# One arm of a branch in a fused adapter and feed-forward kernel: TensorE's unrolled products become a loop over the tiles

## What was changed

In the general arm, TensorE's products over the 11 tiles become a loop whose body is written once. For that all tiles are 128 wide: the last one's weights are filled up with zeros, `down_ps` is cleared by VectorE and every product is added onto it, and the loop waits for a count of one on three semaphores that it clears itself, so the high and low parts of h get semaphores of their own in that arm. The in-order arm's instructions are as before.

```diff
-                def h_low(m, h):
+                def h_low(m):
...
-                        h_low(m, 0)
+                        pool.wait_ge(general_h_hi_made, m + 1)
+                        pool.tensor_tensor(h_lo[:, 0], h_in[:, 0], h_hi[:, 0].bitcast(F32), ALU.subtract
+                                           ).then_inc(general_h_lo_made, 1)
...
+                    dve.memset(down_ps, 0.0)
                     for m in range(FT):
...
+                        if n < P:
+                            settle(dve.memset(general_w, 0.0))
+                            settle(dve.memset(general_d, 0.0))
...
-            def split_product(out, w_hi, w_lo, v_hi, v_lo, start, stop):
+            def split_product(out, w_hi, w_lo, v_hi, v_lo, start, stop, onto=False):
...
-                    for m in range(FT):
-                        n = width(m)
-                        pe.wait_ge(w_lo_made, m + 1)
+                    with pe.Fori(0, FT):
+                        pe.wait_ge(w_lo_made, 1)
+                        pe.sem_clear(w_lo_made)
                         for half in range(2):
                             for k in range(KT):
-                                at = (k * 2 + half) * n
-                                mm = split_product(gu_ps[0:n, half, :], gu_w[:, 0, at:at + n], gu_w[:, 1, at:at + n],
+                                part = slice((k * 2 + half) * P, (k * 2 + half + 1) * P)
+                                mm = split_product(gu_ps[:, half, :], gu_w[:, 0, part], gu_w[:, 1, part],
                                                    y_hi[:, k, :], y_lo[:, k, :], k == 0, k == KT - 1)
                             mm.then_inc(general_filled, 1)
-                        pe.wait_ge(dw_lo_made, m + 1)
-                        pe.wait_ge(h_lo_made, m + 1)
+                        pe.wait_ge(dw_lo_made, 1)
+                        pe.sem_clear(dw_lo_made)
+                        pe.wait_ge(general_h_lo_made, 1)
+                        pe.sem_clear(general_h_lo_made)
                         for j in range(KT):
                             part = slice(j * P, (j + 1) * P)
-                            mm = split_product(down_ps[:, j, :], d_w[0:n, 0, part], d_w[0:n, 1, part],
-                                               h_hi[0:n, m % H_SLOTS], h_lo[0:n, m % H_SLOTS], m == 0, m == FT - 1)
+                            mm = split_product(down_ps[:, j, :], d_w[:, 0, part], d_w[:, 1, part], h_hi[:, 0],
+                                               h_lo[:, 0], False, True, onto=True)
                         mm.then_inc(general_done, 1)
```

More of the change, by code:

```diff
@@ L200, in adaln_ffn @@
         w_scaled, w_hi_made, w_lo_made = sem("w_scaled"), sem("w_hi_made"), sem("w_lo_made")
-        general_filled, general_gated, general_h_made = (sem("general_filled"), sem("general_gated"),
-                                                         sem("general_h_made"))
+        general_filled, general_gated = sem("general_filled"), sem("general_gated")
+        general_h_made, general_h_hi_made, general_h_lo_made = (sem("general_h_made"), sem("general_h_hi_made"),
+                                                                sem("general_h_lo_made"))
         dw_scaled, dw_hi_made, dw_lo_made = sem("dw_scaled"), sem("dw_hi_made"), sem("dw_lo_made")
@@ L348, in h_high @@
                                        ).then_inc(h_hi_made, 1)
-                def h_low(m, h):
+                def h_low(m):
                     n = width(m)
                     pool.wait_ge(h_hi_made, m + 1)
-                    pool.tensor_tensor(h_lo[0:n, m % H_SLOTS], h_in[0:n, h],
+                    pool.tensor_tensor(h_lo[0:n, m % H_SLOTS], h_in[0:n, m % 2],
                                        h_hi[0:n, m % H_SLOTS].bitcast(F32), ALU.subtract).then_inc(h_lo_made, 1)
@@ L361, in form @@
                         h_high(m - 1)
-                        h_low(m - 1, (m - 1) % 2)
+                        h_low(m - 1)
                     down_weights(FT - 1)
@@ L465, in form @@
                     for m in range(FT):
-                        n = width(m)
                         act.wait_ge(w_scaled, m + 1)
-                        act.activation(gu_w[:, 0, 0:2 * KT * n], general_w[:, 0:2 * KT * n], ACT.Copy
-                                       ).then_inc(w_hi_made, 1)
+                        act.activation(gu_w[:, 0, :], general_w, ACT.Copy).then_inc(w_hi_made, 1)
                         act.wait_ge(general_filled, 2 * m + 1)
-                        act.activation(gate[0:n, 0], gu_ps[0:n, 0, :], ACT.Silu).then_inc(general_gated, 1)
+                        act.activation(gate[:, 0], gu_ps[:, 0, :], ACT.Silu).then_inc(general_gated, 1)
                         act.wait_ge(dw_scaled, m + 1)
-                        act.activation(d_w[0:n, 0, :], general_d[0:n, :], ACT.Copy).then_inc(dw_hi_made, 1)
+                        act.activation(d_w[:, 0, :], general_d, ACT.Copy).then_inc(dw_hi_made, 1)
                         act.wait_ge(general_h_made, m + 1)
-                        act.activation(h_hi[0:n, m % H_SLOTS], h_in[0:n, 0], ACT.Copy).then_inc(h_hi_made, 1)
+                        act.activation(h_hi[:, 0], h_in[:, 0], ACT.Copy).then_inc(general_h_hi_made, 1)
             in_both_forms(act, form)
@@ L715, in form, with in_halves @@
                     settle(unpack_high(*down_zeros(range(FT))))
+                    def in_halves(columns, n):
+                        return columns.rearrange("p g (h n) -> p g h n", n=n)
+                    dve.memset(down_ps, 0.0)
                     for m in range(FT):
@@ L723, in form @@
                             unpack_gate_up(m)
-                        w = general_w[:, 0:2 * KT * n]
-                        w_by_group = w.rearrange("p (g n) -> p g n", g=GU_GROUPS)
-                        settle(dve.scalar_tensor_tensor(w_by_group, q_of(m, U8), BIAS, general_z_of(m, U8), ALU.add, ALU.add))
+                        if n < P:
+                            settle(dve.memset(general_w, 0.0))
+                            settle(dve.memset(general_d, 0.0))
+                        w = general_w.rearrange("p (g h n) -> p g h n", h=2, n=P)[:, :, :, 0:n]
+                        settle(dve.scalar_tensor_tensor(w, in_halves(q_of(m, U8), n), BIAS,
+                                                        in_halves(general_z_of(m, U8), n), ALU.add, ALU.add))
                         dve.wait_ge(scales_gathered, 16 * (KT + 1) * (m + 1))
-                        dve.tensor_tensor(w_by_group, w_by_group,
-                                          general_s.rearrange("p (g n) -> p g n", g=GU_GROUPS)[:, :, 0:2 * n],
-                                          ALU.mult).then_inc(w_scaled, 1)
+                        scales = general_s.rearrange("p (g n) -> p g n", g=GU_GROUPS)[:, :, 0:2 * n]
+                        dve.tensor_tensor(w, w, in_halves(scales, n), ALU.mult).then_inc(w_scaled, 1)
                         dve.wait_ge(w_hi_made, m + 1)
-                        dve.tensor_tensor(gu_w[:, 1, 0:2 * KT * n], w, gu_w[:, 0, 0:2 * KT * n].bitcast(F32),
-                                          ALU.subtract).then_inc(w_lo_made, 1)
+                        dve.tensor_tensor(gu_w[:, 1, :], general_w, gu_w[:, 0, :].bitcast(F32), ALU.subtract
+                                          ).then_inc(w_lo_made, 1)
                         unpack_down(m)
@@ L739, in form @@
                         dve.wait_ge(dw_hi_made, m + 1)
-                        dve.tensor_tensor(d_w[0:n, 1, :], general_d[0:n], d_w[0:n, 0, :].bitcast(F32),
-                                          ALU.subtract).then_inc(dw_lo_made, 1)
+                        dve.tensor_tensor(d_w[:, 1, :], general_d, d_w[:, 0, :].bitcast(F32), ALU.subtract
+                                          ).then_inc(dw_lo_made, 1)
                         dve.wait_ge(general_filled, 2 * m + 2)
                         dve.wait_ge(general_gated, m + 1)
-                        dve.tensor_tensor(h_in[0:n, 0], gate[0:n, 0], gu_ps[0:n, 1, :], ALU.mult
-                                          ).then_inc(general_h_made, 1)
+                        dve.tensor_tensor(h_in[:, 0], gate[:, 0], gu_ps[:, 1, :], ALU.mult).then_inc(general_h_made, 1)
                     dve.wait_ge(general_done, FT)
@@ L753, in _ @@
         def _(pe):
-            def split_product(out, w_hi, w_lo, v_hi, v_lo, start, stop):
-                pe.matmul(out, w_hi, v_hi, start=start, stop=False)
-                pe.matmul(out, w_hi, v_lo, start=False, stop=False)
-                return pe.matmul(out, w_lo, v_hi, start=False, stop=stop)
+            def split_product(out, w_hi, w_lo, v_hi, v_lo, start, stop, onto=False):
+                pe.matmul(out, w_hi, v_hi, start=start, stop=False, skip_group_check=onto)
+                pe.matmul(out, w_hi, v_lo, start=False, stop=False, skip_group_check=onto)
+                return pe.matmul(out, w_lo, v_hi, start=False, stop=stop, skip_group_check=onto)
```

## What the kernel has to compute

```python
x = jax.random.normal(..., (128, 32, 512), jnp.float32)          # itok: (128,), one adapter of 32 per batch

def cond(x, adapter_mapping, W, b, lora_As, lora_Bs):             # W 512x512, adapters of rank 16
    base_out = jnp.einsum('bti,oi->bto', x, W) + b
    lora_h = jnp.einsum('bti,bir->btr', x, lora_As[adapter_mapping])
    return base_out + jnp.einsum('btr,bro->bto', lora_h, lora_Bs[adapter_mapping]) * 2.0

def dequant(qw, qz, sc, g_idx):                                   # 4-bit weights and zeros, packed by 8
    wq, zq = unpack_rows(qw), unpack_columns(qz) + 1.0
    return sc[g_idx] * (wq - zq[g_idx])

def ffn(x, ..., g_idx_gu, g_idx_down):                            # 512 -> 2 x 1376 -> 512
    inter = jnp.einsum('bsh,hf->bsf', x, dequant(qweight_gu, qzeros_gu, scales_gu, g_idx_gu))
    gate, up = inter[..., :1376], inter[..., 1376:]
    return jnp.einsum('bsf,fh->bsh', silu(gate) * up, dequant(qweight_down, qzeros_down, scales_down, g_idx_down))

# setup: g_idx_gu = arange(512) // 128, g_idx_down = arange(1376) // 128
return x + ffn(cond(x, itok, ...), ...)
```

## Where the time went without the edit

| what | before |
|---|---|
| time, median of 3 runs | 102.34 us (102.34 to 102.67) |
| the profiled execution's own time | 102.5 us |
| its span, slowest core (all 8: 99.5 to 100.7) | 100.7 us |
| TensorE busy | 85.1 us (85%), 354 products |
| VectorE busy | 76.4 us (76%) |
| ScalarE busy | 57.1 us (57%) |
| GpSimd busy | 43.6 us (43%) |
| code fetched, queue q8 | 5 packets, 0.08 MB |
| code fetched, queue q14 | 5 packets, 0.04 MB |

### Profiler output for the unedited kernel

The page is one execution under the profiler, slowest core; times in us unless marked ns, Lnnn a source line. Parts: engine busy times, 40 slices in busy tenths (PEclk is TensorE's granted clock), DMA queues, the critical chain, the costliest instruction groups (busy, mean ns, idle before and its releaser), DMA issues.

```text
span 100.7 us, 1207 instructions; the slowest of 8 cores (99.5 to 100.7 us)
## 1 busy us (share of the span) xinstructions
PE 85.1 (85%) x354; PEld 65.2 (65%) x354; DVE 76.4 (76%) x144; ACT 57.1 (57%) x90; POOL 43.6 (43%) x54
## 2 busy tenths in 40 slices
PE   0049999997899899999899799999999999999400
PEld 0037888784778567678585687887878877678200
DVE  0250988499388899999999998989999688895800
ACT  0543636000477646759689486977878696783000
POOL 1087060170400076767647358484755545291000
PEclk9999999999999999999999999999999999999995
DMA  0889999397970000000000000000000000000460
GB/s 24 224 225 342 280 295 261 92 165 199 269 198 2 3 0 0 0 0 0 3 0 0 0 7 0 0 0 0 0 0 3 0 7 0 0 0 7 157 249 24
DMA packets 4282, 7.64 MB, mean 76 GB/s; under 512 B 848, under 2 KB 1840, under 8 KB 4272
## 3 DMA queue, kind: packets, MB, share of 16 engines
q1 hardware_dynamic: 3088, 5.35, 19.5%
q10 hardware_dynamic: 864, 1.12, 3.8%
q0 software_dynamic: 320, 1.05, 3.5%
HBM read 6.46 MB, written 1.05 MB: 75 GB/s over the span
## 4 chain that ended last, share of the span: by engine, by line
PE 48%; DVE 21%; DMA 13%; issue 6%; SPq 4%; DVEq 0%
PE psum L829 16%; PE psum L832 15%; DMA q_gu_sb<-q_gu 13%; PE psum L846 7%; PE psum L854 7%; PE psum L807 3%; DVE h_in L653 3%; DVE x_in L697 3%; DVE gu_sum L591 2%; DVE q_gu_sb L575 2%; DVE psum L644 2%; DVE q_d_sb L581 2%; SPq L273 2%; DVE z_d_sb L536 1%; SPq L247 1%
## 5 line engine op out<-in xcount | busy, mean ns | idle before, releaser
L829 PE MATMUL psum<-y_hi,gu_w 128*128 128x512 f32 (+1 forms) x88 | 36.1, 411 | 1.8 <-DVE psum L644 1.1
L832 PE MATMUL psum<-y_lo,gu_w 128*128 128x512 f32 (+1 forms) x88 | 34.6, 393 | 0.0
L644 DVE TENSOR_SCALAR psum<-psum,ratios 128x512 f32<-128x512 f32 (+1 forms) x33 | 24.7, 757 | 3.3 <-PE psum L832 3.3
L420 ACT ACTIVATE psum<-psum,ratios 128x512 f32<-128x512 f32 (+1 forms) x33 | 21.7, 663 | 7.4 <-PE psum L832 7.2
L321 POOL TENSOR_SCALAR gu_w<-gu_sum 128x1024 fp32r<-128x1024 uint8 (+1 forms) x11 | 11.4, 1033 | 26.7 <-DVE gu_sum L591 26.7
L829 PEld LDWEIGHTS psum<-y_hi,gu_w 128*128 128x128 f32 (+1 forms) x88 | 16.3, 185 | 9.3 <-DVE psum L644 3.3
L433 ACT ACTIVATE psum<-psum,ratios 128x512 f32<-128x512 f32 x30 | 18.2, 659 | 2.7 <-PE psum L854 2.7
L832 PEld LDWEIGHTS psum<-y_lo,gu_w 128*128 128x128 f32 (+1 forms) x88 | 16.3, 186 | 3.5
L846 PE MATMUL psum<-x_hi,d_w 128*128 128x512 f32 (+1 forms) x44 | 17.3, 397 | 0.0
L854 PE MATMUL psum<-x_lo,d_w 128*128 128x512 f32 (+1 forms) x44 | 17.2, 396 | 0.0
L353 POOL TENSOR_TENSOR x_lo<-h_in,x_hi 128x512 fp32r<-128x512 f32 x10 | 13.1, 1312 | 0.8
(11 more groups left out here) (56 smaller groups left out, 85.2 us busy)
## 6 DMA issues: line engine op xcount, KB each, us to landing
x_in<-xT SPq DMA_DIRECT2D x4, 256.0 KB, 3.0
wc_in<-wcT ACTq DMA_DIRECT2D x4, 256.0 KB, 6.3
outT<-x_in SPq DMA_DIRECT2D x4, 256.0 KB, 3.0
q_gu_sb<-q_gu SPq DMA_DIRECT2D x4, 192.0 KB, 8.4
q_gu_sb<-q_gu SPq DMA_DIRECT2D x2, 304.0 KB, 6.7
q_d_sb<-q_d SPq DMA_DIRECT2D x2, 224.0 KB, 4.9
zw_gu<-z_gu SPq DMA_DIRECT2D x1, 256.0 KB, 12.1
zw_gu<-z_gu SPq DMA_DIRECT2D x1, 240.0 KB, 5.9
```

Of the source, the lines that this page charges most:

```text
L420: act.activation(gu_ps[0:n, bank, :], gu_ps[0:n, bank, :], ACT.Copy, scale=r_gu[0:n, m, 0, g:g + 1]).then_inc(gu_passed[bank], 1)
L644: dve.tensor_scalar(gu_ps[0:n, bank, :], gu_ps[0:n, bank, :], r_gu[0:n, m, 1, g:g + 1], None, ALU.mult).then_inc(gu_passed[bank], 1)
L829: pe.matmul(out, w, y_hi[:, g, :], start=(g == 0), stop=False, skip_group_check=(g > 0))
L832: pe.matmul(out, w, y_lo[:, g, :], start=False, stop=True, skip_group_check=(g > 0)).then_inc(gu_filled[bank], 1)
```

## Expected

The prediction took the output store to bound the kernel's end, with TensorE's late code fetch delaying it: 102.34 - 0.7 = 101.6 us, 8 in 10 between 100.7 and 102.4 us; faster 0.60, same 0.33, slower 0.07.

## Measured

The edit saved 1.1% of the run time.

The changed kernel takes 101.52 us (median of 4 runs), and the kernel before, with one more run beside it, 102.5 us. The ratio is 0.9892, with a 95% interval of 0.9851 to 0.9933: 1.1% faster.

A forecast was written before the change was run, and what follows sets the result against it.

The forecast's parts named there:

- nothing before the end would move: In-order arm, up to the end: every changed instruction lies in the other arm, so no product, eviction or wait is touched.
- q8 is TensorE's and q14 another engine's: Code queues at the end: q8 must be TensorE's, its blocks following TensorE's pace; q14 belongs to another engine.
- the store's tail is one or two late DMA engines: Output store, 98 to 100 us: 31 and 33 GB/s, DMA share 0.11 and 0.08, two engines late as code went between.
- q14 would stay, and cap the gain: End of the kernel: q14's fetch stays, its arm about as long; if q14 alone holds the store, 102.3 us; same 0.33.
- The size: End of the kernel: TensorE's late fetch goes, slow cores end like quick ones, 1.0 us at most, 0.7 us taken.
- the gap between cores whose TensorE fetch came late and cores where it came early: Spans: 100.7 and 100.6 us on cores 0 and 4 (late), 99.7 and 99.5 us on cores 1 and 7 (earlier).

## Looking back

### Why the prediction was right

**The cause.** The kernel ends with the store of the output, and a block of code that TensorE's queue, q8, fetched in the middle of it held one DMA engine's share of that store back. TensorE's untaken arm, 396 products long, lay between its last instruction and its closing one, and the jump over it brought two fetches. The first began at 92.3 to 93.0 us, before the store, and TensorE reached its closing instruction behind it. The second is the one in the store, and TensorE did not need it to get there: on every core it began 1.0 to 2.1 us after the closing instruction (on core 0 that stood at 95.9 us, the fetch started between 97.4 and 97.8). With the arm written as a loop both are gone, the closing instruction is reached at 91.9 us, q8 falls from 5 packets to 3, and the kernel is 1.1% faster. With the loop alone unrolled again, the other edits kept, it took 102.31 us, a ratio of 1.0011 (0.9969 to 1.0053) to the kernel before: the loop is all of the gain.

**That nothing before the end would move** held: all 354 products, the engines' busy times and the drains of GpSimd (89.2 before, 88.8 us after) and ScalarE (90.8, 90.4 us) are the same within the spread of the cores.

**That q8 is TensorE's and q14 another engine's** held. Unrolling TensorE's loop alone turned q8 from 3 packets back to 5 and left q14 at 5; leaving out VectorE's part of the untaken arm alone turned q14 from 5 to 4 and left q8 at 3. So q14's late code is VectorE's.

**That the store's tail is one or two late DMA engines** held. With no code fetched from 94 us on, SyncE waited 1.8 to 2.4 us for its last transfer, on every core; in the changed kernel 2.5 to 4.1 us, and before 3.9 to 5.0 us. With TensorE's fetch alone in the store, eight packets, one engine's share of a quarter of the output, started on the slowest core only as that fetch ended, at 99.8 us, when all others had been done since about 98 us.

**That q14 would stay, and cap the gain,** held, and this is why 1.1% came and not more. The two fetches can be told apart by ratios to the kernel before:

| code fetched while the store runs | ratio to the kernel before | 95% interval |
|---|---|---|
| TensorE's and VectorE's (the kernel before) | 1 | |
| TensorE's alone | 0.9969 | 0.9942 to 0.9995 |
| VectorE's alone (the changed kernel) | 0.9892 | 0.9851 to 0.9933 |
| none | 0.9719 | 0.9682 to 0.9757 |

The second and the fourth of these kernels also lack VectorE's part of the untaken arm and have 32 small memsets ahead of its program, which put VectorE's fetch out of the store; they were timed in another session, on another chip, each beside the kernel before. Against the kernel without any fetch, TensorE's fetch alone costs 0.9969 - 0.9719 = 2.5%, VectorE's alone 1.7%, both together 2.8%. (With VectorE's part of the untaken arm left out of the changed kernel but no memsets added, a fetch of VectorE's still fell into the store, and the ratio was 0.9916: 2.0%.) The second and the fourth kernel differ in the change of the diff alone, so with VectorE's fetch out of the store that change is worth 2.5%. The costs don't add up; I read that as the store ending when the later of two late engines ends. The change removed the dearer of the two, and the cheaper one then set the end, 1.7% above what the store needs.

**The size** was nearly right, 0.7 us forecast and 1.1 us measured (0.0108 x 102.34). It was taken from the gap between cores whose TensorE fetch came late and cores where it came early. The slowest core did end where the quick ones of before had (99.6 against 99.5 to 99.8 us). But the quick ones had not been free of the fetch, only less hurt, and gained too: all cores' spans fell, by 1 us in the median (100.3 to 99.3 us). And the gap was read from four cores; the other four do not bear it out. On core 6 the fetch began at 97.4 us and the span was 99.8 us, on cores 3 and 5 it began at 96.5 and 96.2 us and the spans were 100.5 and 100.4 us. So that 0.7 us came near was in part luck. What does go with the span is how long VectorE's packet in the store took: in the kernel before 0.8 to 1.2 us on the three cores of 99.5 to 99.8 us and 1.6 to 2.1 us on the five of 100.2 to 100.7; in the changed kernel 0.4 to 0.8 us on the three of 97.3 to 98.3 us and 1.1 to 1.9 us on the five of 99.3 to 99.6. What makes it long the runs don't show.

Two finer readings were loose. In the kernel before the tail was not simply two engines late side by side, of which one is taken away: TensorE's alone would have given nearly the whole time. And that a short jump alone does not free the store was not seen beforehand: with VectorE's untaken arm left out of the changed kernel as well, its queue had one late packet less, but the one that was left, which VectorE didn't wait for, fell into the store, and the time stayed at 101.63 us; moving that one ahead of the store gave the 0.9719.

The Trainium skill, in Runtime: NRT & Kernel Launch, section Instruction fetch mechanics, says that each engine's sequencer fetches its program over a DMA queue of its own in blocks of 16 KiB, and that a taken branch to code outside the loaded window forces a fetch before the engine goes on. The trace agrees for TensorE, with 5 packets of 0.08 MB on q8 and its closing instruction at 95.9 us instead of 91.9; VectorE's packets on q14 are of half that size, 5 with 0.04 MB. The same section of the Trainium skill calls the cost of crossing a block boundary mostly hidden. From the store it was not hidden here: the packet that VectorE fetched in it, without waiting for it once its far jump was gone, cost 2.0% (ratio 0.9916 with it, 0.9719 without).

### What to carry to other kernels

Code that never runs can cost time: look at the last microseconds for an "instruction" queue that is active beside the final store, and at a DMA share of one or two sixteenths behind it; a stretch of 0 GB/s there can hold a packet that began before it. What helped here was to keep an engine's last jump short (a loop in the untaken arm) and to let the last block boundary fall ahead of the store. Look for the fetch that follows an engine's closing instruction, too, not only for the one that the engine waits for. And two disturbances of one transfer need not add (2.5% and 1.7% alone made 2.8% together), so removing one may pay only down to the other.

### What the runs showed of the hardware that was not expected

An engine's queue fetched code even after the engine had reached its closing instruction: with a short jump VectorE drained at 94.8 us and still a packet of q14 came at 96.0 us; in the kernel before TensorE drained at 95.9 us on core 0 and a packet of q8 came between 97.4 and 97.8 us. 32 memsets of one element each, 0.94 us in all, moved VectorE's fetch out of the store.

One packet of code of 16 KB, under 2% of the output's 1.05 MB, delayed the end of the store by 2.5% of the kernel, about 2.6 us (0.025 x 103.35). On the slowest core the packet itself took 2.05 us, and the eight packets of 2 KB behind it about 1.0 us more, 16 GB/s, where the store's 375 GB/s over sixteen engines are 23 GB/s for one. In that kernel the packet in the store took 2.1 to 2.6 us on three cores and 0.9 to 1.3 us on the others. Why it varies so was not tried.
